# Sharing early tests, copies and products anew between ScalarE and VectorE in an 8-core graph attention kernel

### Which function is being tuned?

```python
h = x @ W                                     # x: 8192 x 128
e = leaky_relu((h @ a_src)[:, None] + (h @ a_dst)[None, :], 0.2)
valid = (adj > 0) & (h.sum(axis=1) != 0)[None, :]
att = softmax(where(valid, e, -1e9), axis=1)
att = where(valid, att, 0.0)
L = valid.sum(axis=1)
top = att.max(axis=1)
attention = where(att >= 1e-4, att, 0.0) * L[:, None]
attention = where((top > 1e-4)[:, None], attention, 0.0)
out = layernorm(x + elu(h + attention @ h))
```

### Which lines change?

- The copy of h out of PSUM (`save_h`) goes from VectorE to ScalarE; VectorE keeps the copy of s, d, z. The copy `h_own` goes from ScalarE to VectorE.
- VectorE makes 26 of the early tests, each for blocks 0 and 1 at once, from a copy of the rows in SBUF (`early_row`); ScalarE makes 10 double and 56 single ones, where it made 24 and 80.
- Products of six groups instead of four are ScalarE's, eight halves of groups before the first main step instead of five.
- The variance plus epsilon goes from GpSimd to VectorE; GpSimd's order is set by step.
- The tests that VectorE makes in the main steps go from 15 to 56; some sums of masks are held back to later steps on TensorE.
- In the last step, the transposes of A stand ahead of the last 3 chunks of the C products.

```diff
-NO_MASK_STEPS = (10, 21, 37)
+NO_MASK_STEPS = (10, 21, 35, 37, 38)
-H_DEPTH = 3
-H_GATE = (2, 4)
-S_ROWS_BEHIND = 3
+GATE_TRIO, GATE_PIECE = 2, 4
+S_ROWS_BEHIND = 1
-EARLY_PAIRS = 3
-EXPS_AFTER = 4
-LOG_0_BEHIND = 1
-PRODUCTS_ON_ACT = (3, 4, 5, 6)
-ACT_PRODUCTS_EARLY = ((3, 0), (3, 1), (4, 0), (4, 1), (5, 0))
-ACT_HALVES_AFTER = {16: ((5, 1), (6, 0)), 17: ((6, 1),)}
-UNITS = {3: 2, 4: 4, 5: 5, 6: 6, 7: 8, 8: 10, 9: 10, 10: 10, 11: 11, 12: 12, 13: 13, 14: 13, 15: 15, 16: 16, 17: 17,
-         18: 19, 19: 20, 20: 20, 21: 22, 22: 23, 23: 24}
-DVE_TESTS = {30: 2, 26: 3, 33: 2, 39: 1, 25: 1, 23: 1, 22: 1, 35: 1, 32: 1, 31: 1, 43: 1}
+EARLY_PAIRS = 4
+EXPS_AFTER = 3
+DVE_EARLY = (5, 7, 6, 4, 3, 1, 0, 0)
+HOLD_STATS = (15, 17, 20, 22, 24, 26, 27, 28, 30, 32, 37)
+ACT_PER_PAIR, DVE_PER_PAIR = 1, 3
+LOG_0_BEHIND = 4
+PRODUCTS_ON_ACT = (2, 3, 4, 5, 6, 7)
+ACT_PRODUCTS_EARLY = ((2, 0), (2, 1), (3, 0), (3, 1), (4, 0), (4, 1), (5, 0), (5, 1))
+ACT_HALVES_AFTER = {15: ((6, 0),), 16: ((6, 1),), 17: ((7, 0),), 18: ((7, 1),)}
+UNITS = {3: 2, 4: 4, 5: 4, 6: 6, 7: 7, 8: 8, 9: 8, 10: 8, 11: 10, 12: 13, 13: 14, 14: 14, 15: 14, 16: 16, 17: 16,
+         18: 17, 19: 17, 20: 17, 21: 20}
+DVE_TESTS = {30: 3, 34: 2, 41: 3, 36: 1, 44: 6, 19: 4, 26: 3, 33: 2, 39: 3, 23: 1, 35: 4, 31: 1, 38: 5, 45: 2, 42: 4, 43: 4, 17: 1, 37: 4, 20: 1, 24: 2}
...
-COPY_SUMS_AT = [LAST_MASK[n] + late for n, late in enumerate((1, 1, 2, 1))]
-FACTORS_AT = [LAST_MASK[n] + late for n, late in enumerate((1, 1, 2, 2))]
-THRESHOLDS_AT = [LAST_MASK[n] + late for n, late in enumerate((2, 1, 3, 3))]
+COPY_SUMS_AT = [LAST_MASK[n] + late for n, late in enumerate((1, 1, 2, 2))]
+FACTORS_AT = [LAST_MASK[n] + late for n, late in enumerate((1, 1, 2, 3))]
+THRESHOLDS_AT = [LAST_MASK[n] + late for n, late in enumerate((2, 1, 2, 3))]
-THRESHOLD_AT_PE = [LAST_MASK[n] + late for n, late in enumerate((3, 1, 3, 3))]
+THRESHOLD_AT_PE = [LAST_MASK[n] + late for n, late in enumerate((6, 1, 2, 3))]
...
 # TensorE
                     for c, k in enumerate(chunks_of(g)):
+                        if m == NM - 1 and side == 1 and c == CH - 3:
+                            to_rows_a(NB - 1)
...
-                while taken[0] < NM and STEP_OF_MASK[max(STAT_ORDER[0:taken[0] + 1])] <= q:
+                while q not in HOLD_STATS and taken[0] < NM and STEP_OF_MASK[max(STAT_ORDER[0:taken[0] + 1])] <= q:
...
-            to_rows(NB - 1)
+            to_rows_c(NB - 1)
...
 # ScalarE
+            act.wait_ge(row_copied, 1)
+            for pair in range(NT // 2):
+                save_h(pair)
+                early_uppers(ACT_PER_PAIR, 2 * TRIO * (pair + 1))
+            act.wait_ge(s_made, 2)
+            nc.scalar.copy(row_sb[:, 1:3, :], row_of[:, 2:4, :]).then_inc(s_copied, 1)
+            early_uppers(EXPS_AFTER, NC)
...
+            early_uppers(len(uppers), NC)
...
 # VectorE
+                    last = vec.tensor_scalar(C[:, :, g, c * B:(c + 1) * B], early_row, dneg[:, k:k + 1], float(INF),
+                                             ALU.is_gt, ALU.mult)
...
-            for t in range(NT // 2):
-                save_h(t)
-                if t == V_AFTER_PAIR:
-                    valid_masks(0)
+            dve.wait_ge(s_made, 1)
+            vec.tensor_copy(early_row, row_of[:, 0:2, :]).then_inc(row_copied, 1)
+            dve.wait_ge(row_copied, 1)
+            for pair in range(NT // 2):
+                save_sdz(pair)
+                if pair < NT // 2 - 1:
+                    early_uppers(DVE_PER_PAIR, 2 * TRIO * (pair + 1))
...
+            early_uppers(len(mine), NC)
+            valid_masks(0)
```

More of the change, by code:

```diff
@@ L50 @@
 NT = -(-NC // TRIO)
-V_AFTER_PAIR = 11
 OWN_X_AFTER = 20
-EARLY_PAIRS = 3
-EXPS_AFTER = 4
-LOG_0_BEHIND = 1
-PRODUCTS_ON_ACT = (3, 4, 5, 6)
-ACT_PRODUCTS_EARLY = ((3, 0), (3, 1), (4, 0), (4, 1), (5, 0))
-ACT_HALVES_AFTER = {16: ((5, 1), (6, 0)), 17: ((6, 1),)}
-UNITS = {3: 2, 4: 4, 5: 5, 6: 6, 7: 8, 8: 10, 9: 10, 10: 10, 11: 11, 12: 12, 13: 13, 14: 13, 15: 15, 16: 16, 17: 17,
-         18: 19, 19: 20, 20: 20, 21: 22, 22: 23, 23: 24}
-DVE_TESTS = {30: 2, 26: 3, 33: 2, 39: 1, 25: 1, 23: 1, 22: 1, 35: 1, 32: 1, 31: 1, 43: 1}
+EARLY_PAIRS = 4
[10 more added lines that the diff above has]
+DVE_TESTS = {30: 3, 34: 2, 41: 3, 36: 1, 44: 6, 19: 4, 26: 3, 33: 2, 39: 3, 23: 1, 35: 4, 31: 1, 38: 5, 45: 2, 42: 4, 43: 4, 17: 1, 37: 4, 20: 1, 24: 2}
 COPY_ACC_CHUNKS = (1, 5)
@@ L95 @@
 LAST_MASK = [STEP_OF_MASK[max(STAT_ORDER[:(n + 1) * NG])] for n in range(NB)]
-COPY_SUMS_AT = [LAST_MASK[n] + late for n, late in enumerate((1, 1, 2, 1))]
-FACTORS_AT = [LAST_MASK[n] + late for n, late in enumerate((1, 1, 2, 2))]
-THRESHOLDS_AT = [LAST_MASK[n] + late for n, late in enumerate((2, 1, 3, 3))]
+COPY_SUMS_AT = [LAST_MASK[n] + late for n, late in enumerate((1, 1, 2, 2))]
+FACTORS_AT = [LAST_MASK[n] + late for n, late in enumerate((1, 1, 2, 3))]
+THRESHOLDS_AT = [LAST_MASK[n] + late for n, late in enumerate((2, 1, 2, 3))]
 ROWS_AT_PE = [LAST_MASK[n] + late for n, late in enumerate((0, 0, 1, 1))]
-ROWS_BEHIND_STATS = (True, True, False, True)
-THRESHOLD_AT_PE = [LAST_MASK[n] + late for n, late in enumerate((3, 1, 3, 3))]
-LOG_AT = [(LAST_MASK[n] + late, c) for n, (late, c) in enumerate(((0, 0), (2, 4), (4, 0), (4, 0)))]
+ROWS_BEHIND_STATS = (True, True, True, False)
+THRESHOLD_AT_PE = [LAST_MASK[n] + late for n, late in enumerate((6, 1, 2, 3))]
+LOG_AT = [(LAST_MASK[n] + late, c) for n, (late, c) in enumerate(((0, 4), (2, 6), (4, 0), (4, 2)))]
 THR = 1e-4
@@ L174, in graph_attention @@
         id_sb = sb("id_sb", [P, P], fp32)
+        early_row = tested[:, 2].rearrange("p c a m -> p (c a m)")[:, 0:2 * B * 4].bitcast(fp32).rearrange(
+            "p (n m) -> p n m", n=2)
         warm = T1[:, 0, 0:1024].bitcast(bf16)
@@ L233, in graph_attention @@
         h_saved = sem("h_saved")
-        own_copied = sem("own_copied")
+        upper_dve = sem("upper_dve")
+        row_copied = sem("row_copied")
+        dneg_made = sem("dneg_made")
         top_ready = sem("top_ready")
@@ L339, in over_features, with parts_of_pair, act_chunks @@
             return col.unsqueeze(2).to_broadcast([P, tiles, F])
+        def parts_of_pair(pair):
+            t = 2 * pair + 1
+            bank = pair_banks[pair % len(pair_banks)]
+            parts = [(slice(trio(t - 1)[0], trio(t)[-1] + 1), bank[:, :, 0:TRIO * WIDE])] if t < NT - 1 else [
+                (slice(trio(u)[0], trio(u)[-1] + 1), bank[:, u % 2:u % 2 + 1, 0:len(trio(u)) * WIDE])
+                for u in (t - 1, t)]
+            return [(at, made.rearrange("p b (c w) -> p b c w", w=WIDE)) for at, made in parts]
+        def act_chunks(g):
+            return range(g * CH + DVE_EARLY[g], (g + 1) * CH)
         blk = ctx.enter_context(nc.Block())
@@ L396, in _ @@
             for t in range(NT):
-                wait(pe, h_saved, t // 2 + 1 - H_DEPTH)
-                if t == H_GATE[0]:
-                    pe.wait_ge(xT_loaded[H_GATE[1]], 16)
+                wait(pe, h_saved, t // 2 + 1 - len(pair_banks))
+                if t == GATE_TRIO:
+                    pe.wait_ge(xT_loaded[GATE_PIECE], 16)
                 bank = pair_banks[t // 2 % len(pair_banks)][:, t % 2, :]
@@ L444, in threshold, with to_rows_a, to_rows_c @@
                 last.then_inc(thr_ready, 1)
+            def to_rows_a(k):
+                pe.wait_ge(acc_copied, 2 * k + 1)
+                for t in range(T):
+                    last = nc.tensor.transpose(trA[:, t * P:(t + 1) * P], accS[0][:, t * P:(t + 1) * P], id_sb[:])
+                last.then_inc(trA_done, 1)
+            def to_rows_c(k):
+                pe.wait_ge(acc_copied, 2 * k + 2)
+                for t in range(T):
+                    last = nc.tensor.transpose(trC[:, t * P:(t + 1) * P], accS[1][:, t * P:(t + 1) * P], id_sb[:])
+                last.then_inc(tr_done, 1)
             def main(m):
@@ L464, in main @@
                 last.then_inc(main_done, 1)
[L466 to L475, removed]
             pe.wait_ge(stat_weights, 1)
@@ L496, in _ @@
                     if m == LAST_MAIN[n] + AT_COPY - 1:
-                        to_rows(n)
-            to_rows(NB - 1)
+                        to_rows_a(n)
+                        to_rows_c(n)
+            to_rows_c(NB - 1)
         @blk.scalar
@@ L521, in test, with save_h, early_uppers @@
                 return nc.scalar.activation(dst, src, ACT.Relu, scale=BIG, bias=dbig[:, k:k + 1], saturate=False)
-            def early_uppers(blocks, g):
-                for c, k in enumerate(chunks_of(g)):
+            def save_h(pair):
+                act.wait_ge(sdz_copied, pair + 1)
+                for at, made in parts_of_pair(pair):
+                    last = nc.scalar.copy(WB[:, at, :].rearrange("p (b c) f -> p b c f", b=made.shape[1]),
+                                          made[:, :, :, 0:F])
+                last.then_inc(h_saved, 1)
+            uppers = [((0, 1), k) for g in range(EARLY_PAIRS) for k in act_chunks(g)] + [
```

(71 more changed lines are left out.)

### Where does the old version spend its time?

The page is one execution under the profiler, slowest core; times in us unless marked ns, Lnnn a source line. Parts: engine busy times, 40 slices in busy tenths (PEclk is TensorE's granted clock), DMA queues, the critical chain, the costliest instruction groups (busy, mean ns, idle before and its releaser), DMA issues. The chain is left out here.

```text
span 224.1 us, 4424 instructions; the slowest of 8 cores (221.2 to 224.1 us)
## 1 busy us (share of the span) xinstructions
PE 169.3 (76%) x1702; PEld 136.0 (61%) x1702; DVE 170.7 (76%) x330; ACT 184.3 (82%) x436; POOL 20.6 (9%) x31
## 2 busy tenths in 40 slices
PE   0689921613225379959999999999999999999970
PEld 0479920201102147737888778877888898988850
DVE  0025799899999999799999999999986942456333
ACT  2069969999999999699999999889878998569310
POOL 6000020000000000700000000024002100031001
PEclk9999995555555558988999999999999999999998
DMA  2999999999999999965555572000000000000000
GB/s 54 302 327 328 335 337 338 319 347 342 351 338 333 317 323 318 324 238 189 193 186 187 197 285 85 3 1 3 23 4 0 26 0 0 4 0 25 1 0 23
DMA packets 8628, 39.27 MB, mean 175 GB/s; under 512 B 928, under 2 KB 3360, under 8 KB 4512
## 3 DMA queue, kind: packets, MB, share of 16 engines
q1 hardware_dynamic: 8608, 39.00, 51.8%
HBM read 38.47 MB, written 0.52 MB: 174 GB/s over the span
## 5 line engine op out<-in xcount | busy, mean ns | idle before, releaser
L521 ACT ACTIVATE tested<-banks,sdz 128x256 fp8e4<-128x256 f32 (+1 forms) x241 | 114.9, 709 | 0.0
L457 PE MATMUL banks<-T,WB 128*128 128x256 fp8e4 x512 | 64.5, 282 | 2.9 <-DVE T L690 2.8
L457 PE MATMUL banks<-T,WD 128*128 128x256 fp8e4 x512 | 61.8, 274 | 0.0
L457 PEld LDWEIGHTS banks<-T,WB 128*128 128x128 bf16 x512 | 50.1, 101 | 14.4 <-issue 6.2
L457 PEld LDWEIGHTS banks<-T,WD 128*128 128x128 bf16 x512 | 50.5, 99 | 6.3
L690 DVE SCALAR_TENSOR_TENSOR T<-C,tested 128x512 uint32<-128x512 uint32 x64 | 41.7, 693 | 15.9 <-ACT tested L521 15.7
L521 ACT ACTIVATE C<-banks,sdz 128x256 fp8e4<-128x256 f32 (+1 forms) x104 | 43.4, 730 | 11.1 <-DVE sdz L630 11.1
L422 PE MATMUL banks<-C,WE 128*32 128x256 fp8e5 (+1 forms) x512 | 25.6, 336 | 31.0 <-DVE C L675 21.8
L422 PEld LDWEIGHTS banks<-C,WE 128*32 128x32 bf16 x512 | 12.8, 110 | 41.8 <-DVE C L675 27.2
L642 DVE TENSOR_SCALAR V<-xT_all 128x2048 uint8<-128x2048 int32 x17 | 21.0, 1233 | 0.0
L405 PEld LDWEIGHTS banks<-W_wide,xT_all 128*128 128x128 f32 x128 | 17.5, 218 | 3.1 <-issue 1.8
(11 more groups left out here) (88 smaller groups left out, 101.7 us busy)
## 6 DMA issues: line engine op xcount, KB each, us to landing
xT_all<-adj SPq DMA_DIRECT2D x17, 1024.0 KB, 10.4
adj<-adj SPq DMA_DIRECT2D x15, 1024.0 KB, 12.9
xT_all<-xT SPq DMA_DIRECT2D x7, 512.0 KB, 10.3
xT_all<-xT SPq DMA_DIRECT2D x2, 256.0 KB, 5.7
xN<-x SPq DMA_DIRECT2D x1, 512.0 KB, 13.4
out<-xN SPq DMA_DIRECT2D x4, 128.0 KB, 2.2
E<-WT SPq DMA_DIRECT2D x1, 64.0 KB, 2.0
W_wide<-W SPq DMA_DIRECT2D x1, 64.0 KB, 3.7
```

Of the source, the lines that this page charges most:

```text
L457: last = nc.tensor.matmul(acc_of(n, side), weights[:, k, :, part], chunk(masks[:, m % RT, :], c).bitcast(fp8), start=(first and c == 0 and ...
L521: return nc.scalar.activation(dst, src, ACT.Relu, scale=BIG, bias=dbig[:, k:k + 1], saturate=False)
```

### How long did it take before?

| what | value |
| --- | --- |
| median of 3 runs | 225.79 us |
| profiled execution, its own time | 225.93 us |
| its span, slowest core (others 221.2 to 221.9) | 224.1 us |
| TensorE matmuls / VectorE / ScalarE busy | 169.3 / 170.7 / 184.3 us |
| VectorE busy in each 10 us from 40 to 90 us | 9.37, 10.00, 9.72, 10.00, 10.00 us |
| VectorE idle behind the trios of h (L630), waiting for TensorE | 6.7 us |
| ScalarE early double test, 128x512 (L521) | 12.5 us for 21, 0.60 us each |
| VectorE double test, 128x512 (L658) | 5.4 us for 12, 0.45 us each |
| VectorE product of one group, 128x1024 (L704) | 1.22 us |
| VectorE low part of one group (L720) | 1.33 us |
| ScalarE products (L573), 64 of one chunk = 4 groups | 21.8 us |
| last main matmul ends | 216.32 us |

### What did the forecast say?

The prediction took TensorE as nearly always busy from the main products' start at 79.50 us, leaving an earlier start, idle time, clock and tail to win. Terms +0.5 - 2.0 - 0.7 - 0.5, about -2.7 us, gave 223.0 us, range 218.5 to 227.5.

### Did it help?

Run time went down by 0.85%.

The changed kernel takes 224.12 us (median of 20 runs) beside 225.97 us for the kernel before (20 runs): the ratio is 0.9915 with a 95% interval of 0.9896 to 0.9934, so 1.9 us or 0.85% faster.

What follows compares the result with a forecast made beforehand.

Steps and rivals of the forecast that it cites:

- ScalarE relieved by some 3 us, if at all, up to 140 us: ScalarE up to 140 us: double tests leave, copies of h and two groups of products come, relieving it by some 3 us.
- Some 17 us off: ScalarE loses 26 double tests, 14 doubles of 0.60 us and 24 singles of 0.37 us, some 17 us.
- 9 us of copies: ScalarE takes over the copies of h from VectorE, about 9 us in all.
- 9 to 11 us of products: ScalarE gets two more groups of products, 9 to 11 us.
- The first cut at about the same time, up to 1 us later: VectorE before the main products: copies given up against double tests and one more unit; entered in the sum as +0.5 us.
- one more unit: VectorE has one more unit of weights ahead of the first cut, 1.3 us.
- 2 us of the idle time ahead of block 1, 0.7 us for the clock: Behind the first cut: two VectorE units fewer and four tests off ScalarE win 2 us; a clock falling less, 0.7 us.
- The other 41 tests buy little: Main steps: the other 41 tests leaving ScalarE buy little, with TensorE busy throughout from 100 us on; no term in the sum.
- The tail is 0.5 us shorter: End of the kernel: transposing A inside the last products and forming the variance on VectorE save 0.5 us.

### Why was the prediction right or wrong?

The forecast was 223.0 us, 2.8 us faster than 225.79; measured were 224.12 us, 1.9 us faster than 225.97. Direction and range held, but that the size came near is luck: the sum left out the main cause, and the gains that it did add up are cancelled by losses it did not have.

**The main cause was missed.** The forecast had no term for the place of TensorE's second matmul of row scores, which the change moves from behind the fourth trio of h to behind the second. With that constant alone the kernel before took 223.95 us instead of 225.99; with it alone undone the changed kernel took 226.2 to 226.5 us, as slow as before. The matmul's 1.02 us now run inside TensorE's wait for x, and they carry a slow TensorE over its step to full rate: on the latest core of before, 12 matmuls behind that wait took 3.01 us instead of 1.62. The kernel before with that matmul left where it was and the wait filled with matmuls of zeros took 225.00 us instead of 226.04. So of some 2 us in all, 0.75 to 1.0 us is the rate behind the wait, and the rest goes, by difference, to the hidden matmul. The diff showed the constant, and TensorE's wait there could have been read in the trace.

**ScalarE relieved by some 3 us, if at all, up to 140 us.** Nearly so, but not by the terms listed. Some 17 us off against 9 us of copies and 9 to 11 us of products is 1 to 3 us more work, not less; six more tests that VectorE takes over by step 28 (12 instead of 6) and a copy less go the other way. Measured on core 1 it was 1.9 us less (busy 123.9 us of the first 140 instead of 125.8), and the other 13.7 us of its relief came behind 140 us, where TensorE is busy 9 tenths or more of nearly every slice of the course.

**"The first cut at about the same time, up to 1 us later."** The size held (1.1 us later in the median core), the terms only in part. The tables are 0.8 us earlier, which was not forecast. From there to the first cut it is 2 us longer (on core 1 43.2 instead of 41.2 us). VectorE has 10 low parts instead of 7 and 4 products instead of 6 in that stretch, from the start of each to that of the next instruction 12.06 instead of 8.30 us and 4.54 instead of 6.81 us, and 0.60 us for the copy of its own h: +3.76 - 2.27 + 0.60 = +2.1 us. The forecast counted one more unit (1.3 us, measured 1.5) and left out the copy; and since VectorE is full from the tables to the cut, the two come to the 2 us.

**"2 us of the idle time ahead of block 1, 0.7 us for the clock."** Against the late start, step 18 won 1.0 us and step 21 1.5 us, in the median core; but at both one sum of masks (0.62 us) fewer had been made than before. At step 24, with as many sums made, 1.2 us were won, which is the late start and no more. The granted clock differed from core to core: on four of eight cores it did not fall at all between 94 and 106 us, on the others it fell to 0.50 as it did on all cores before.

**"The other 41 tests buy little."** This step failed (the 41 count the four of block 1's first step once more, so 37 are others). With VectorE's tests alone as before, the changed kernel took 227.28 us, 3.2 us more. The forecast weighed the tests against the kernel before, where TensorE is busy from 100 us on; but ScalarE has two more groups of products now, and without the tests off it TensorE does wait (4.7 us between 80 and 112 us on core 1, 2.9 with them). With the weights' products and units alone as before it took 226.54 us, and with both as before 225.69 us: the pair is worth 1.6 us, not 5.7. That 225.69 us is also 1.7 us more than the kernel before with the early row matmul alone, so the rest of the change costs about what the pair wins; which part of the rest costs it was not isolated.

**Not forecast: what was won is lost again at step 30.** From step 28 to 30 the median core took 10.3 us instead of 9.0. TensorE on core 1, in the changed kernel:

```profile
143.68 1.91 PE L489 MATMUL banks<-T,WB 128*128 128x256 fp8e4 x16 [1.21 <-DVE T L735]
145.43 1.91 PE L489 MATMUL banks<-T,WD 128*128 128x256 fp8e4 x16
147.27 1.93 PE L440 MATMUL banks<-C,WE 128*32 128x256 fp8e4 x64
```

and in the kernel before:

```profile
143.58 0.38 PE L442 MATMUL banks<-id_sb,small 128*128 128x128 f32 x2
143.89 0.62 PE L422 MATMUL banks<-C,WE 128*32 128x256 fp8e4 x16
144.71 1.91 PE L457 MATMUL banks<-T,WB 128*128 128x256 fp8e4 x16 [0.19 <-DVE T L690]
146.45 1.91 PE L457 MATMUL banks<-T,WD 128*128 128x256 fp8e4 x16
148.29 0.62 PE L422 MATMUL banks<-C,WE 128*32 128x256 fp8e4 x16
```

The changed kernel waits 1.21 us for a cut behind VectorE's first steps of block 0's rows, where the kernel before had a sum of masks of 0.62 us and two transposes to run and waited 0.19 us. The changed kernel holds its sums back at these steps, so TensorE has nothing else in its queue, and then makes four at once (1.93 us) where before two were left to make (1.24 us). So about half of the loss is work that had only been put off, and most of the lead of 1.1 us at step 28 was none. That the held sums are the reason for the wait was read from the traces, not tested.

**"The tail is 0.5 us shorter."** The mechanism is there, its size is 0.3 us. From the last main product's end to the last normalisation it is 5.58 us before and 5.29 us changed. The changed kernel on core 1:

```profile
212.06 0.38 PE L467 MATMUL banks<-id_sb,E 128*128 128x128 f32 x2
...
212.47 0.42 DVE L825 TENSOR_TENSOR E<-banks,FA 128x256 f32<-128x256 f32 x1 [7.32 <-PE banks L467]
...
213.13 0.37 ACT L536 COPY E<-banks 128x256 f32<-128x256 f32 x1 [1.59 <-PE banks L489]
213.55 0.20 PEld L473 LDWEIGHTS banks<-id_sb,E 128*128 128x128 f32 x2 [0.74 <-ACT E L536]
...
214.10 0.61 DVE L833 SCALAR_TENSOR_TENSOR E<-banks,FC,E 128x128 f32<-128x128 f32 x2 [0.74 <-PE banks L473]
```

A's transposes and both steps of VectorE are done before C comes, and VectorE then waits 0.74 us for C's copy and transposes, which were never hidden by A's.

### What carries over to other kernels?

Read every wait of the first 30 us on every core, not only on the slowest, and put independent work of the same engine into it: a delay there reaches the end on a kernel that is full afterwards, and the metric is the slowest core. When two engines are both full, price a shift of work together with its counter-shift; undone one by one, two halves of an exchange show 5.7 us where the pair is worth 1.6. When a sum is moved out of one gap, look at what the engine then has in its queue at the next one, and compare two kernels at points where they have done the same work: a step that starts 1.1 us earlier with two sums owing has won next to nothing.

### What did the runs show of the hardware?

TensorE's first row matmul took 2.05 us (core 0 of the kernel before) and its second, when reached at full rate, 1.02 us. A core that came to a wait of 1 us before it had stepped up to full rate was still slow behind it (3.01 us for the next 12 matmuls instead of 1.62 us), and its lag of 2.6 us behind the median core stayed to the end. With some 1 us of other matmuls ahead of that wait (the row matmul, or three of zeros) the next 12 ran at full rate on all 48 cores of six profiles; without them five of 16 cores were slow.

The clock records of the trace of before begin only at 10.3 to 17.3 us, each with the step to full rate, so a clock column that reads 1.00 ahead of the first record says nothing: there the durations tell the rate.
